# Attention in a pre-norm decoder layer: softmax sums turned in 32 by 32 blocks and inverted on VectorE, in place of TensorE's gathering and transposing products

## The chip, the cores and the metric

The kernel runs on one core of a Trainium2 chip. The metric is device time in microseconds (us) of one execution, as the median of several. The engines have queues of their own and meet at semaphores: PE (TensorE, matmuls; PEld its weight loads), DVE (VectorE), ACT (ScalarE), POOL (GpSimd) and SP (it issues most DMAs).

## What is computed

One decoder layer on x of 4 x 512 x 256: self-attention, cross-attention to a context of the same size, and a mixture of 8 experts, each with a layer norm ahead and a residual. Both attentions have 16 heads of 16 columns. The change touches the division by the softmax sums alone:

```python
scores = jnp.einsum('bhqd,bhkd->bhqk', q, k) / SCALING
att = jax.nn.softmax(scores, axis=-1)
out = jnp.einsum('bhal,bhlv->bhav', att, v)
out = jnp.transpose(out, (0, 2, 1, 3)).reshape(b, n, d)
out = out @ w_proj + b_proj
```

The cross-attention adds biases and a mask. The experts (a top-2 gate, four GELU networks and four spline networks) follow both attentions and take some 1390 us; nothing of them changes.

## The kernel before

`attention` (line 66) is called twice, first for self-attention (`cross` false, tile names with `s_`), then for cross-attention (`x_`). It works through 4 batches `b` of 512 queries and keys and, in each, 4 groups `g` of 4 heads. One such pair is a step, `step(b, g)`; step (0, 0) is straight code, a loop over b holds g = 1, 2, 3 and the next batch's g = 0, and the last batch's g = 1, 2, 3 are straight code again. Every engine walks the same steps in 8 units `u`, and what it does in a unit is written out by hand; nothing is planned at run time. A step holds three streams of work:

- **the next group's maxima.** TensorE writes 16 blocks of scores (128 queries x 512 keys, `scores`, line 574) into two PSUM banks in turn, and VectorE reduces each to its row maxima (`maximum`, lines 813 and 816). Score s waits for `max_ready` of maximum s-2. `SCORES_IN` gives how many stand in each unit: 3, 3, 3, 3, 2, 2, 0, 0. Numbered from 0, score 9 opens unit 3, score 12 unit 4 and score 14 unit 5. After maximum 15 VectorE splits the maxima in two parts (lines 821 and 823), and the item `M` hands them to the exponentials as further rows of Q.
- **this group's weighted values.** TensorE writes the scores again, keys on partitions (line 586; line 589 adds the mask in cross-attention), ScalarE takes exponentials (line 710), and `weighted_values` (line 599) multiplies them with V. V has a column of ones behind each head's 16 columns, so a head's 32 rows of the result hold 16 rows of values, the row of softmax sums (row `HD`), and zeros. ScalarE copies the [128, 512] result to `OT` (line 717, `o_out`).
- **items.** The rest of TensorE's work: transposes of the normalised input (`T`), projections (`K`, `Q`, `V`), their spreading by head (`KD`, `QD`), the mask turned (`MT`), the output projection (`OUT`). The function `items` lists which stand early or late in a unit. Items take two PSUM banks in turn, and each waits until the item two places ahead has been read.

Normalising the group before goes through two items. `SUM`, last in unit 2, takes the four heads' sums of each 128 queries to a row (line 549, `OT` times the constant `pick_sums`); VectorE inverts them (line 771) and repeats each 32 times (line 773). `R`, first in unit 4, turns the repeated inverses back, heads on partitions (line 555), and VectorE multiplies `OT` by them out of PSUM (line 776). GpSimd then splits `OT` in a high and a low part (lines 424 and 426), of which `OUT`, in units 6 and 7 of g = 0, makes the output projection. After the last step `END` runs `SUM`, `R` and `OUT` once more with nothing beside them.

On VectorE there stand further: the next batch's normalised tiles in g = 1 (line 227; one a unit, 8 in self-attention, 4 in cross-attention, of which the last releases the items `T`), the copies of `V` (line 767, in g = 2) and `MT` (line 769, in g = 3 and g = 0 of cross-attention). In self-attention GpSimd also splits the experts' weights (lines 1359 and 1362) in units 1, 2, 3 and 7.

Of the kernel before, what the change touches and what calls it, by code (L numbers as in the profile page):

```python
# [16 lines left out]
P = 128  # L17
# [48 lines left out]
def attention(nc, cross, X, psum, const, dram, load_constants=None, prepare_constants=None, store=None):  # L66
# [23 lines left out]
    def items(g, first=False, last=False):  # L90
# [17 lines left out]
        if not first:  # L108
            put(2, "SUM", -1 if g == 0 else 0, (g - 1) % HG, late=True)
            put(4, "R", -1 if g == 0 else 0, (g - 1) % HG)  # L110
# [36 lines left out]
    END = [("SUM", 0, HG - 1), ("R", 0, HG - 1), ("OUT", 0, 0), ("OUT", 0, 1)]  # L147
# [6 lines left out]
    with ExitStack() as ctx:  # L154
# [25 lines left out]
        inv_sums, inv_rows = sb("inv_sums", [P, TT, 4]), sb("inv_rows", [P, TT, 4, PAD])  # L180
# [16 lines left out]
        scoresT_ready, probs_ready, inverted = sem("scoresT_ready"), sem("probs_ready"), sem("inverted")  # L197
# [158 lines left out]
        with nc.Block() as block:  # L356
# [24 lines left out]
            def _(pool):  # L381
# [36 lines left out]
                def split_weighted(b, g, n):  # L418
# [3 lines left out]
                    wait_read(pool, n)  # L422
# [37 lines left out]
                def step(b, g, n, first, last):  # L460
                    for u, (early, late) in enumerate(items(g, first, last)):
# [8 lines left out]
                        if u == 5 and g == 3 and not last:  # L470
                            for v in range(3):
                                pool.wait_ge(av_ready, b * NT + 4 * v + 4)
                                place_values(b + 1, v)
                        if u == 5 and g == 0 and not first:
                            pool.wait_ge(av_ready, b * NT)
                            place_values(b, 3)
                        for item in early + late:
                            if item[0] == "R":
                                split_weighted(b + item[1], item[2], n)
                            elif item[0] in ("T", "K", "Q"):  # L480
                                low_part(item, b + 1, n)
# [5 lines left out]
                split_weighted(B - 1, HG - 1, next_item(n))  # L487
# [3 lines left out]
            def _(pe):  # L491
                ident, ident_b, ident_r = const["ident"], const["ident_b"], const["ident_r"]

                def item_products(item, b, n):
# [51 lines left out]
                    elif kind == "SUM":  # L546
                        pe.wait_ge(o_out, b * HG + i + 1)
                        for t in range(TT):
                            ins = pe.matmul(out[:, 4 * t:4 * t + 4], OT[:, i % 2, t * P:(t + 1) * P],
                                            const["pick_sums"], start=True, stop=True)  # L550
                    elif kind == "R":
                        for back in (1, 2):
                            wait_read(pe, (n[0], n[1] - back))
                        for t in range(TT):
# [1608 lines left out]
```

## Time and profile before

| | us |
|---|---|
| median of 3 runs (2263.91 to 2266.12) | 2264.91 |
| the profiled execution | 2270.82 |
| its span, first to last instruction | 2269.0 |
| self-attention, first full step to the last | about 60 to 412 |
| cross-attention, the same | about 483 to 863 |
| experts | about 880 to 2269 |

Times in the trace count from the span's start. The profile names a group of instructions by line, engine, operation and tiles (`out<-in`); "waits" puts an engine's idle time down to what ended it. Matmuls overlap each other, and the spans of their rows with them.

### The profile page before, as it was taken

Reading aid. Unit: us, or ns where it says so; the run is one execution under the profiler, and the core shown is the slowest. Engines: PE = TensorE matmul, PEld = TensorE weight load, DVE = VectorE, ACT = ScalarE, POOL = GpSimd, SP = SyncE. Lnnn points to the kernel's source line nnn. Section 1 sums busy time; section 2 is a strip of 40 time slices with the busy share of each in tenths; the row PEclk is TensorE's granted clock in tenths of the full one; section 3 lists DMA queues with packets and bytes.
Section 4 is the critical chain, followed back from the end, with each engine's and each line's share of the span. In section 5 each row is a group of like instructions: output and inputs, shape, how many; then the busy total and the mean of one; then the engine's idle time right before and its main releaser. Section 6 shows DMA issues by size and latency. Waiting matters only on the chain. (4 is left out here: it accounts for less than half of the span.)

```text
span 2269.0 us, 38262 instructions
## 1 busy us (share of the span) xinstructions
PE 2081.7 (92%) x12243; PEld 1640.3 (72%) x12280; DVE 1428.1 (63%) x2937; ACT 1128.8 (50%) x1606; POOL 664.3 (29%) x654
## 2 busy tenths in 40 slices
PE   4898989689999996889999979999999999999997
PEld 2565655455555554778888868888998889988887
DVE  8666656256656662767556636666677676776774
ACT  4665666446566652232222225445655456554554
POOL 3564454423232313346778400000001000000001
PEclk8999999789999997999999989999999999999998
DMA  2352535300000003832745869989999899998963
GB/s 101 122 164 93 164 111 166 118 19 29 1 28 0 0 1 111 234 118 90 220 147 162 263 237 420 361 343 373 373 376 363 345 370 376 375 366 344 369 251 112
DMA packets 160117, 465.97 MB, mean 205 GB/s; under 512 B 23779, under 2 KB 94178, under 8 KB 130736
## 3 DMA queue, kind: packets, MB, share of 16 engines
q1 hardware_dynamic: 153040, 457.95, 54.1%
q0 software_dynamic: 7008, 7.18, 1.7%
q8 instruction: 34, 0.56, 0.1%
q14 instruction: 35, 0.29, 0.0%
HBM read 379.65 MB, written 87.56 MB: 206 GB/s over the span
## 5 line engine op out<-in xcount | busy, mean ns | idle before, releaser
L1851 PE MATMUL psum<-k_w,k_basis_h 128*128 128x256 f32 (+1 forms) x3040 | 638.4, 308 | 17.3 <-DVE k_basis_l L1928 16.9
L1851 PEld LDWEIGHTS psum<-k_w,k_basis_h 128*128 128x128 f32 x3040 | 494.6, 192 | 51.0 <-DVE k_basis_l L1928 20.1
L1851 PE MATMUL psum<-k_w,k_basis_l 128*128 128x256 f32 (+1 forms) x1520 | 464.5, 306 | 0.0
L1820 ACT ACTIVATE k_square<-k_a,marks 128x1024 f32<-128x1024 f32 x152 | 173.7, 1143 | 389.7 <-DVE k_a L1947 299.1
L1798 POOL DMA_INDIRECT out<-k_Y,k_token x38 | 67.0, 1762 | 912.3 <-DVE k_Y L1995 826.9
L1851 PEld LDWEIGHTS psum<-k_w,k_basis_l 128*128 128x128 f32 x1520 | 291.9, 192 | 12.3
L1928 DVE SCALAR_TENSOR_TENSOR k_basis_l<-k_square,k_basis_h 128x1024 fp32r<-128x1024 f32 x228 | 279.6, 1226 | 7.8
L813 DVE CUSTOM_DVE_ANT_0 psum<-psum,x_mask_bias 128x512 f32<-128x512 f32 x256 | 176.2, 703 | 127.2 <-PE psum L574 122.4
L1823 ACT ACTIVATE k_square<-k_square 128x1024 f32<-128x1024 f32 x228 | 241.9, 1061 | 7.2
L816 DVE TENSOR_REDUCE s_neg_max<-psum 128x1 f32<-128x512 f32 x256 | 167.9, 686 | 95.4 <-PE psum L574 95.3
L1557 ACT ACTIVATE m_hidden<-psum,m_b 128x512 f32<-128x512 f32 x128 | 88.0, 688 | 277.5 <-PE psum L1499 264.3
L1925 DVE TENSOR_SCALAR k_basis_h<-k_square 128x1024 fp32r<-128x1024 f32 x228 | 157.8, 692 | 94.2 <-ACT k_square L1823 80.4
L1851 PE MATMUL psum<-first_w,k_basis_h 128*128 128x512 f32 x608 | 194.9, 401 | 12.7 <-DVE k_basis_l L1928 12.7
L1586 DVE CAST m_hid_h<-m_hidden 128x512 fp32r<-128x512 f32 x128 | 86.1, 673 | 145.7 <-ACT m_hidden L1557 143.6
L1362 POOL TENSOR_TENSOR c_low<-c_raw,c_high 128x512 fp32r<-128x512 f32 x128 | 167.5, 1309 | 23.6 <-POOL c_high L1359 22.8
L710 ACT ACTIVATE x_probsT<-psum 128x512 f32<-128x512 f32 x256 | 142.7, 598 | 63.0 <-PE psum L589 45.2
L710 ACT ACTIVATE s_probsT<-psum 128x512 f32<-128x512 f32 x256 | 140.7, 599 | 51.1 <-PE psum L586 49.8
L1511 PE MATMUL psum<-m_w_h,m_hid_h 128*128 128x256 f32 x512 | 147.0, 287 | 4.5 <-DVE X L1596 4.3
L1511 PE MATMUL psum<-m_w_h,m_hid_l 128*128 128x256 f32 x512 | 145.5, 284 | 0.0
L1511 PE MATMUL psum<-m_w_l,m_hid_h 128*128 128x256 f32 x512 | 145.4, 284 | 0.0
L1851 PEld LDWEIGHTS psum<-first_w,k_basis_h 128*128 128x128 f32 x608 | 114.9, 191 | 40.5 <-issue 13.3
L574 PE MATMUL psum<-KT,x_QT 128*128 128x512 f32 x256 | 118.7, 481 | 13.0 <-DVE x_neg_max L813 9.1
(306 smaller groups left out, 4010.2 us busy)
## 6 DMA issues: line engine op xcount, KB each, us to landing
k_w<-w_split SPq DMA_DIRECT2D x152, 1024.0 KB, 8.1
first_w<-w_split SPq DMA_DIRECT2D x38, 2048.0 KB, 7.9
k_w<-w_split SPq DMA_DIRECT2D x38, 2048.0 KB, 10.3
c_raw<-in_kan_sl_W SPq DMA_DIRECT2D x128, 256.0 KB, 3.8
w_split<-c_high SPq DMA_DIRECT2D x128, 256.0 KB, 2.5
w_split<-c_low SPq DMA_DIRECT2D x128, 256.0 KB, 3.0
listed<-d_blank SPq DMA_DIRECT2D x1, 8712.0 KB, 33.0
first_taken<-listed SPq DMA_DIRECT2D x19, 264.0 KB, 2.8
```

Source lines behind the costliest of these rows:

```text
L574: pe.matmul(psum[:, S_BANK + s % 2, :], QT[:, h // 2, t * P:(t + 1) * P], KT[:, h, :], start=True, stop=True).then_inc(scores_ready, 1)
L710: act.activation(probsT[:, t % 2, 2 * (u % 2) + i, :], psum[:, C_BANK + c % 3, :], ACT.Exp).then_inc(probs_ready, 1)
L813: ins = dve.tensor_tensor_reduce(out=bank, in0=bank, in1=mask_bias[:, s // 4, :], scale=-1.0, scalar=3e38, op0=ALU.add, op1=ALU.min, accum ...
L816: ins = dve.tensor_reduce(out, bank, AX_X, ALU.max, negate=True)
L1362: pool.tensor_tensor(low, raw, high.bitcast(F32), ALU.subtract).then_inc(self.low_ready, 1)
L1511: ins = pe.matmul(out, hid[:, f % 4, at], w[:, f, :],  start=(f == 0 and i == 0 and t % 2 == 0), stop=(f == FC - 1 and i == 2), skip_group ...
L1557: act.activation(hidden[:, f % 2, :], psum[:, f % UP_BANKS, :], ACT.Gelu, bias=b1[:, bass.ds(e, 1), f]).then_inc(gelu_ready, 1)
L1820: ins = act.activation(s, a1[:], ACT.Tanh, bias=const["grid"][:, u:u + 1])
L1823: act.activation(s, s, ACT.Square).then_inc(square_ready, 1)
L1851: ins = pe.matmul(o, x[:, r, q, at], w[:, part, q, :], start=(first and q == 0 and i == 0 and opens), stop=(last and q == 3 and i == 2), s ...
L1925: dve.tensor_scalar(basis_h[:, r], s, -1.0, None, ALU.add).then_inc(basis_high, 1)
L1928: dve.scalar_tensor_tensor(low, wide, 1.0, high.bitcast(F32), ALU.subtract, ALU.subtract).then_inc(basis_ready, 1)
```

## The change

Normalising leaves TensorE and PSUM. VectorE turns `OT` in blocks of 32 x 32 (four head rows by sixteen blocks), so that each head's sums stand in a column on 32 partitions; it inverts these 16 columns, spaced by 32; turns the inverses, each repeated 32 times, back in the same way; and multiplies `OT` by the result, both in SBUF. The four operations stand in unit 3, with one maximum behind each of the first three; in the last step and at the end they follow each other directly. The items `SUM` and `R` and the constant `pick_sums` go. GpSimd's split waits for the new semaphore `normed`, at the head of unit 4.

```diff
@@ items
-        if not first:
-            put(2, "SUM", -1 if g == 0 else 0, (g - 1) % HG, late=True)
-            put(4, "R", -1 if g == 0 else 0, (g - 1) % HG)
...
-    END = [("SUM", 0, HG - 1), ("R", 0, HG - 1), ("OUT", 0, 0), ("OUT", 0, 1)]
+    END = [("OUT", 0, 0), ("OUT", 0, 1)]
...
-        inv_sums, inv_rows = sb("inv_sums", [P, TT, 4]), sb("inv_rows", [P, TT, 4, PAD])
+        inv_sums, turned, inv_rows = sb("inv_sums", [P, S // PAD]), sb("turned", [P, S]), sb("inv_rows", [P, S])
@@ GpSimd
-                def split_weighted(b, g, n):
+                def split_weighted(b, g):
...
-                    wait_read(pool, n)
+                    pool.wait_ge(normed, b * HG + g + 1)
...
                         if u == 5 and g == 3 and not last:
+                            wait_read(pool, values)
...
+                        if u == 4 and not first:
+                            split_weighted(b - 1 if g == 0 else b, (g - 1) % HG)
                         for item in early + late:
-                            if item[0] == "R":
-                                split_weighted(b + item[1], item[2], n)
-                            elif item[0] in ("T", "K", "Q"):
+                            if item[0] in ("T", "K", "Q"):
@@ TensorE
-                    elif kind == "SUM":
-                        pe.wait_ge(o_out, b * HG + i + 1)
-                        for t in range(TT):
-                            ins = pe.matmul(out[:, 4 * t:4 * t + 4], OT[:, i % 2, t * P:(t + 1) * P],
-                                            const["pick_sums"], start=True, stop=True)
-                    elif kind == "R":
-                        for back in (1, 2):
-                            wait_read(pe, (n[0], n[1] - back))
-                        for t in range(TT):
-                            ins = pe.matmul(out[:, t * P:(t + 1) * P], inv_rows[:, t].rearrange("p j d -> p (j d)"),
-                                            ident, start=True, stop=True)
@@ VectorE
-                    elif kind == "SUM":
-                        dve.reciprocal(inv_sums[:].rearrange("p t j -> p (t j)"), src[:, 0:4 * TT]).then_inc(inverted, 1)
-                        dve.wait_ge(inverted, b * HG + i + 1)
-                        ins = dve.tensor_copy(inv_rows[:], inv_sums[:].unsqueeze(3).to_broadcast([P, TT, 4, PAD]))
-                    elif kind == "R":
-                        o = OT[:, i % 2, :]
-                        ins = dve.tensor_tensor(o, o, src, ALU.mult)
...
+                def normalise(b, g, part):
+                    at, o = b * HG + g + 1, OT[:, g % 2, :]
+                    if part == 0:
+                        dve.wait_ge(o_out, at)
+                        dve.transpose(turned[:], o).then_inc(sums_turned, 1)
+                    elif part == 1:
+                        dve.wait_ge(sums_turned, at)
+                        dve.reciprocal(inv_sums[:], turned[:].rearrange("p (b c) -> p b c", c=PAD)[:, :, HD]).then_inc(inverted, 1)
+                    elif part == 2:
+                        dve.wait_ge(inverted, at)
+                        dve.transpose(inv_rows[:], inv_sums[:].unsqueeze(2).to_broadcast([P, S // PAD, PAD])).then_inc(spread, 1)
+                    else:
+                        dve.wait_ge(spread, at)
+                        dve.tensor_tensor(o, o, inv_rows[:], ALU.mult).then_inc(normed, 1)
...
+                        if u == 3 and not first:
+                            for part in range(4):
+                                normalise(b - 1 if g == 0 else b, (g - 1) % HG, part)
+                                if part < SCORES_IN[u] and not (last and ahead):
+                                    maximum(b + ahead, group, s)
+                                    s += 1
...
+                for part in range(4):
+                    normalise(B - 1, HG - 1, part)
                 for item in END:
```

Where the instructions stand is shown for step (3, 2) of self-attention, the last that still has scores; it is straight code, so rows that repeat are merged. On VectorE before, lines 816, 771, 773 and 776 are the maxima, the reciprocal, the repeating copy and the multiply:

```order
L816 TENSOR_REDUCE s_neg_max<-psum 128x1 x9
L771 RECIPROCAL s_inv_sums<-psum 128x16
L773 COPY s_inv_rows<-s_inv_sums 128x512
L816 TENSOR_REDUCE s_neg_max<-psum 128x1 x5
L776 TENSOR_TENSOR s_OT<-s_OT,psum 128x512
L816 TENSOR_REDUCE s_neg_max<-psum 128x1 x2
```

On VectorE in the changed kernel at the same place (its line numbers are other ones: 798 the maxima, 812 and 818 the transposes, 815 the reciprocal, 821 the multiply):

```order
L798 TENSOR_REDUCE s_neg_max<-psum 128x1 x9
L812 STREAM_TRANSPOSE s_turned<-s_OT 128x512
L798 TENSOR_REDUCE s_neg_max<-psum 128x1
L815 RECIPROCAL s_inv_sums<-s_turned 128x16
L798 TENSOR_REDUCE s_neg_max<-psum 128x1
L818 STREAM_TRANSPOSE s_inv_rows<-s_inv_sums 128x512
L798 TENSOR_REDUCE s_neg_max<-psum 128x1
L821 TENSOR_TENSOR s_OT<-s_OT,s_inv_rows 128x512
L798 TENSOR_REDUCE s_neg_max<-psum 128x1 x4
```

The multiply stood behind maximum 13 and stands now ahead of maximum 12; four operations stand between maxima 8 and 12 where there were two.

On TensorE before, from score 8 (the first row) to score 13 (line 574; 586 are the scores with keys on partitions, 599 the weighted values, 549 `SUM`, 555 `R`):

```order
L574 MATMUL psum<-KT,s_QT 128x512
L549 MATMUL psum<-marks,s_OT 128x4 x4
L574 MATMUL psum<-KT,s_QT 128x512
L586 MATMUL psum<-s_QT,KT 128x512
L574 MATMUL psum<-KT,s_QT 128x512
L586 MATMUL psum<-s_QT,KT 128x512
L599 MATMUL psum<-s_probsT,V 32x512 x4
L574 MATMUL psum<-KT,s_QT 128x512 x2
L586 MATMUL psum<-s_QT,KT 128x512
L555 MATMUL psum<-ident,s_inv_rows 128x128 x4
L574 MATMUL psum<-KT,s_QT 128x512
```

On TensorE in the changed kernel, the same stretch (563 the scores, 575 those with keys on partitions, 588 the weighted values):

```order
L563 MATMUL psum<-KT,s_QT 128x512 x2
L575 MATMUL psum<-s_QT,KT 128x512
L563 MATMUL psum<-KT,s_QT 128x512
L575 MATMUL psum<-s_QT,KT 128x512
L588 MATMUL psum<-s_probsT,V 32x512 x4
L563 MATMUL psum<-KT,s_QT 128x512 x2
L575 MATMUL psum<-s_QT,KT 128x512
L563 MATMUL psum<-KT,s_QT 128x512
```

Scores 8 and 9 now follow each other directly, and between scores 12 and 13 one product is left.

## Rows read from the trace of the kernel before

**Rows 1.** busy us in cross-attention: PE, PEld, DVE, ACT, POOL; PEclk, DMA

```profile
483.00:863.00 380.00, 365.68 (x2006) 210.82 (x2043) 222.95 (x603) 237.03 (x417) 93.36 (x81) 1.00 0.03 9
```

**Rows 2.** weight loads in time, cross-attention: start us, us, engine, line, operation

```profile
560.44 1.09 PEld L549 LDWEIGHTS psum<-marks,x_OT 128*128 128x128 f32 x8
...
561.36 0.32 PEld L539 LDWEIGHTS psum<-ident_b,x_mask_bias 128*128 128x128 bf16 x4
...
565.04 1.09 PEld L555 LDWEIGHTS psum<-ident,x_inv_rows 128*128 128x128 f32 x8
...
566.04 0.19 PEld L574 LDWEIGHTS psum<-KT,x_QT 128*128 128x128 f32 x1
```

**Rows 3.** waits, self- then cross-attention: us in total, times, longest

```profile
PE psum L574 <- DVE s_neg_max L816: 6.0, 20, 0.4
...
PE psum L574 <- DVE x_neg_max L813: 6.1, 19, 0.5
...
PE psum L564 <- POOL s_OT_l L426: 6.0, 4, 3.0
...
POOL s_OT_h L424 <- DVE s_OT L776: 77.5, 15, 14.4
```

**Rows 4.** four lines of VectorE: ns min/median/max, first and last start, forms

```profile
L816 DVE TENSOR_REDUCE s_neg_max<-psum x256: 671/690/693, 44.1 to 397.5; 128x1 f32<-128x512 f32 x128
...
L1588 DVE TENSOR_TENSOR m_hid_l<-m_hidden,m_hid_h x128: 691/693/1705, 904.8 to 1319.3; 128x512 fp32r<-128x512 f32 x128
...
L773 DVE COPY s_inv_rows<-s_inv_sums x16: 426/427/1471, 85.9 to 417.0; 128x512 f32<-128x512 f32 x16
...
L1928 DVE SCALAR_TENSOR_TENSOR k_basis_l<-k_square,k_basis_h x228: 1224/1226/1289, 1330.8 to 2249.5; 128x1024 fp32r<-128x1024 f32 x114
```

**Rows 5.** timeline, cross-attention, g = 3: maximum 8, mask copy, score 14

```profile
561.02 0.70 DVE L813 CUSTOM_DVE_ANT_0 psum<-psum,x_mask_bias 128x512 f32<-128x512 f32 x1
...
562.29 0.41 DVE L769 COPY x_mask_biasT<-psum 128x512 bf16<-128x512 bf16 x1
...
567.05 0.48 PE L574 MATMUL psum<-KT,x_QT 128*128 128x512 f32 x1
```

**Rows 6.** timeline, self-attention, g = 0: maxima 5 to 8, splitting, score 14, multiply

```profile
250.76 2.57 DVE L816 TENSOR_REDUCE s_neg_max<-psum 128x1 f32<-128x512 f32 x4 [0.97 <-PE psum L574]
...
256.74 1.29 POOL L1362 TENSOR_TENSOR c_low<-c_raw,c_high 128x512 fp32r<-128x512 f32 x1 [0.18 <-POOL c_high L1359]
...
257.51 0.40 PE L574 MATMUL psum<-KT,s_QT 128*128 128x512 f32 x1
...
258.09 0.68 DVE L776 TENSOR_TENSOR s_OT<-s_OT,psum 128x512 f32<-128x512 f32 x1
```

**Rows 7.** timeline, self-attention, g = 1: maxima 6 to 8, a tile, score 14, turning

```profile
276.49 1.96 DVE L816 TENSOR_REDUCE s_neg_max<-psum 128x1 f32<-128x512 f32 x3
...
278.37 0.41 DVE L227 TENSOR_SCALAR s_X<-X,s_moments,s_inverse 128x256 f32 x1
...
282.66 0.50 PE L574 MATMUL psum<-KT,s_QT 128*128 128x512 f32 x1
...
288.33 0.66 PE L507 MATMUL psum<-ident,s_Z 128*128 128x128 f32 x4 [3.00 <-DVE s_Z L227]
```

**Rows 8.** timeline, self-attention, g = 2: maxima 5 to 8, scores 13 and 14

```profile
207.47 2.57 DVE L816 TENSOR_REDUCE s_neg_max<-psum 128x1 f32<-128x512 f32 x4 [0.96 <-PE psum L574]
...
214.64 0.48 PE L574 MATMUL psum<-KT,s_QT 128*128 128x512 f32 x1
...
216.60 0.39 PE L574 MATMUL psum<-KT,s_QT 128*128 128x512 f32 x1
```

**Rows 9.** timeline, end of self-attention: ScalarE's copy, reciprocal, multiply

```profile
414.95 0.58 ACT L717 COPY s_OT<-psum 128x512 f32<-128x512 f32 x1 [1.19 <-PE psum L599]
...
416.75 0.26 DVE L771 RECIPROCAL s_inv_sums<-psum 128x16 f32<-128x16 f32 x1 [6.55 <-PE psum L549]
...
418.74 0.69 DVE L776 TENSOR_TENSOR s_OT<-s_OT,psum 128x512 f32<-128x512 f32 x1 [1.27 <-PE psum L555]
```

More of the change, by code:

```diff
@@ L196, in attention @@
         scores_ready, max_ready, max_split = sem("scores_ready"), sem("max_ready"), sem("max_split")
-        scoresT_ready, probs_ready, inverted = sem("scoresT_ready"), sem("probs_ready"), sem("inverted")
+        scoresT_ready, probs_ready = sem("scoresT_ready"), sem("probs_ready")
+        sums_turned, inverted, spread, normed = sem("sums_turned"), sem("inverted"), sem("spread"), sem("normed")
         av_ready, o_out, norm_step = sem("av_ready"), sem("o_out"), sem("norm_step")
@@ L460, in step @@
                 def step(b, g, n, first, last):
+                    values = (n[0], n[1] - 3)
                     for u, (early, late) in enumerate(items(g, first, last)):
@@ L486, in _ @@
                 n = sections(pool, prepare, step)
-                split_weighted(B - 1, HG - 1, next_item(n))
+                split_weighted(B - 1, HG - 1)
                 pool.wait_ge(norm_step, 2 * HG * B + 2)
@@ L754, in read_item @@
                     b = b + ahead
-                    if kind not in ("V", "MT", "SUM", "R", "OUT"):
+                    if kind not in ("V", "MT", "OUT"):
                         return
@@ L842, in step @@
                     for u, (early, late) in enumerate(items(g, first, last)):
-                        if not (last and ahead):
+                        if u == 3 and not first:
[4 more added lines that the diff above has]
+                                    s += 1
+                        elif not (last and ahead):
                             for _ in range(SCORES_IN[u]):
@@ L846, in step @@
                                 s += 1
+                        if not (last and ahead):
                             if g == 1 and not last and normed < LN * TT:
@@ L2045, in constants_on_host @@
     marks = np.zeros((P, 80), np.float32)
-    marks[np.arange(4) * PAD + HD, 24 + np.arange(4)] = 1
     for j in range(4):
@@ L2085, in build @@
         const = {"ident": ident[:], "ident_b": ident_b[:], "select_max": marks[:, 0:4], "keep_head": marks[:, 4:6],
-                 "experts": marks[:, 8:16], "signs": marks[:, 16:24], "pick_sums": marks[:, 24:28],
+                 "experts": marks[:, 8:16], "signs": marks[:, 16:24],
                  "grid": marks[:, 28:36], "regions": marks[:, 36:40], "numbers": marks[:, 40:40 + GROUPS + 1],
```

## The prediction, made before the changed kernel ran

> **What bounds the kernel now.** I read the views in this order: busy time by stretch, the order of the program on each engine, the waits of TensorE, and the timelines of single groups. The change touches only the two attentions: self-attention, about 60 to 412 us, and cross-attention, about 483 to 863 us. Each is a row of 16 steps, `step(b, g)`, and in 14 of them, the first and the last left out, three streams run side by side: the weighted values of this group of heads, the 16 score products and 16 maxima of the next group, and the normalising of the previous group, which is what changes. I number scores and maxima 0 to 15.
>
> By the matmul rows TensorE looks full in cross-attention: 365.68 of 380 us, at a granted clock of 1.00 [rows 1]. Taken at its word, every product removed would come back as time. The same row says 210.82 us, 55%, for weight loads, of which each product has its own: nearly half of the time none is loaded, so the busy time of matmuls hides waiting. The Trainium skill (Trainium Kernel Development and Optimization, Performance Expectations, "Reading a trace") says the same: matmul busy time is a bad metric because matmuls are pipelined. By the busy row the change would be worth some 60 us; by the load row less, and how much less the waits must tell.
>
> The waits name VectorE. Score s may be written only when maximum s-2 has been read, since there are two score banks; TensorE's products wait for maxima 20 and 19 times [rows 3]. The waits are short because the products to be removed stand where TensorE would otherwise wait: the gathering product lies right behind score 8, when VectorE still has maxima 7 and 8 to do, and the turning product right behind score 12. So the question in each step is not how much TensorE work goes, but when VectorE lets score 14, the last that a maximum holds up, go.
>
> **What goes.** The gathering takes TensorE 0.92 us (560.44 to 561.36) and the turning 1.00 us (565.04 to 566.04) [rows 2]; 32 times 1.9 us is 61 us of products. On VectorE a reciprocal of 0.26 [rows 9], a copy of 0.43 [rows 4] and a multiply from PSUM of 0.68 us [rows 6] go. Dropping the constant, the two items and their bank turns, the new semaphores, and TensorE's freed waits cost nothing. GpSimd's split moves to the head of unit 4 and waits for VectorE instead of an item; in cross-attention it is idle there, in self-attention it has waited for the multiply 15 times, 77.5 us in all [rows 3], so it comes early and nothing queues behind it. The added wait for the values before `place_values` is for copies that VectorE has made earlier in the same step.
>
> **What comes on VectorE.** A transpose of 128x512, a strided reciprocal, a transpose of a broadcast, and a multiply of two SBUF tiles, between maxima 8 and 12, each behind one maximum. The multiply has a row: 0.69 us undisturbed [rows 4]. The reciprocal keeps 0.26 us. No row shows a transpose. Below, the nearest row is the copy of 128x512, 0.43 us; above, the 128x1024 operation, 1.23 us, which is what 512 elements moved twice would take. I take 0.69 us, the row of the maxima, which read 512 elements once, one after the other [rows 4]. The Trainium skill (VectorE: DVE Perf Modes, The three transpose paths) gives 311 ns for 128x128 bf16; an estimate from it, with the 384 further columns at the rate of the maxima's row, is 0.71 us, and the sum below would be worse by under 1 us by it.
>
> Operations that follow each other without waiting start about 0.08 us before the one in front ends (four maxima take 2.57 us [rows 6]), so a step costs 0.61 (transpose), 0.65 (maximum), 0.18 (reciprocal), 0.65, 0.61, 0.65, 0.61 (multiply), 0.69: **4.65 us from the end of maximum 8 to the end of maximum 12**, and score 14 can't start before. Maximum 11 ends after 3.39 us, and score 13 can't start before that. The first transpose waits for ScalarE's copy of the sums, as the gathering product does now, and that one starts 1.2 us earlier, before maximum 8 (560.44 against 561.72 [rows 2, 5]), so it should not wait. Against score 14 as it starts now:
>
> - Cross, g = 3: maximum 8 ends 561.72; the copy of the turned mask (0.41, so 0.33) comes first; 561.72 + 0.33 + 4.65 = 566.70 against 567.05: 0.3 us won [rows 5]. g = 0 and g = 1 carry a like load on VectorE (the mask copy; two normalising tiles of 0.33) and have less TensorE work behind score 13: I take them as level.
> - Self, g = 0: maximum 8 ends 253.33; 257.98 against 257.51: 0.5 us lost [rows 6]. But `OUT` in this step waits for GpSimd, 3.0 us in three steps [rows 3], and the multiply ends earlier: 253.33 + 3.35 = 256.68 in place of 258.09. GpSimd itself is busy until 258.03, so some 0.5 us net is won. g = 3: the same half us lost, with no such wait.
> - Self, g = 1: maximum 8 ends 278.45; with two tiles, 283.76 against 282.66, 1.1 lost. It is not the term: TensorE sits 3.00 us further on waiting for the last normalised tile [rows 7], and that comes later by the added VectorE work, 0.95 us, less the gaps it fills, about 0.4.
> - Self, g = 2: the value products stand behind score 13, so VectorE isn't late. Score 13 could go at 210.04 + 3.39 = 213.43 in place of 214.64: 1.2 us won [rows 8]. Cross, g = 2: I take the same.
> - Last step of each attention: no scores are left, so the products count. Cross 2.0 us; self, where ScalarE's exponentials are nearly as long, 1.0.
> - Ends: from ScalarE's copy (415.53) to the multiply's end (419.43) are 3.90 us [rows 9]; the four operations bare, 0.69 + 0.26 + 0.69 + 0.69, are 2.33, and I round up to 2.5 for handing on: 1.4 us won, twice.
>
> **Contention.** A two-tile operation of VectorE that takes 0.69 us has been listed with up to 1.71 [rows 4]. In self-attention GpSimd starts its weight splitting of 1.29 us at 256.74, right where the multiply would start (256.68) [rows 6]; I charge 1.5 us for all such steps.
>
> **Sum.** Self: -1.5 (g 0, three times), +1.2 (g 1), -3.6 (g 2), +1.5 (g 3), +1.0 (the last batch's g 1 and 2, half a us lost each), -1.0 (last step), +1.5 (contention): -0.9. Cross: -3.6 (g 2), -0.9 (g 3), -2.0 (last step): -6.5. Ends: -2.8. Together -10.2: the profiled execution (2270.82 us, its span 2269.0) would take 2260.6; it was 5.9 us above the median, 2264.9, from which it is **2255 us**. So of 61 us of products taken off TensorE about 50 turn into waiting for maxima.
>
> **Rivals.**
> A, TensorE is the bound after all: VectorE keeps up, and all products come back, 30 x 1.92 + 2.8 = 60 us: 2205. For it, the busy row; against it, in self g = 0 score 14 starts 4.18 us after maximum 8 (257.51 - 253.33) and would have to start at 2.3, while four maxima alone take 2.57 [rows 6].
> B, the transposes move four-byte elements at half rate: 1.23 us each, 1.07 us more per step in the 22 steps where VectorE sets score 14 (28 less the six of g = 2), +24 us: 2279, slower. It ends on the slower side from about 1.0 us per transpose: the forecast's 10 us and the 4.5 us that 0.2% is are then used up (14.5 / 44 = 0.33 over 0.69). For it, no row shows a transpose; against it, nothing in the rows asks two passes. At the low price, 0.43, the time would be 2244.
> C, the multiply fights GpSimd. Half of 1.28 us in 14 self steps, 9 us, eats the gain: 2264, no difference. For it, the 1.71 us row; against it, GpSimd's 77.5 us of waiting for the multiply in self-attention [rows 3]. The Trainium skill (SBUF — State Buffer, Who interferes with whom) says that a VectorE operation with two SBUF inputs contends with a GpSimd one that reads SBUF; by that rule the trace agrees for two-tile operations, and the multiply before, with one input in PSUM, was free of it.
>
> **How the numbers follow.** Forecast 0.55, A 0.07, B 0.18, C 0.20. A measurement of this kernel tells 0.2%, 4.5 us, from no change. The forecast's own spread (0.3 us per step over 28 steps, 2247 to 2263) puts nearly nine tenths of it beyond that: faster 0.55 x 0.88 + 0.07 = 0.55; no difference 0.55 x 0.12 + 0.20 x 0.8 + 0.02 = 0.25; slower 0.20. The range goes from the low price of a transpose, 2244, to most of B, 2276; A and the rest of B stay out.
>
> **What would show it.** The transposes' rows: 0.69 us decides between forecast and B. Score 14 against the end of maximum 8: 4.7 us in self g 0 means that VectorE sets the pace; under 3 means A. TensorE's waits for maxima should grow from 12 to tens of us, with the two products gone from its rows. Multiplies over 1 us in self-attention mean C. Wrong would be: an unshown price (a hold between a transpose and its neighbours), or lost half us in self-attention that ScalarE's waits swallow.

## The result, and the profile after

The changed kernel takes **2239.7 us** (2237.5 to 2241.0, four executions) against 2264.7: a ratio of 0.9888, 95% interval 0.9871 to 0.9905. It is faster, as forecast, but by 25 us instead of 10, and the time lies below the range (2244 to 2276). The profiled execution took 2240.95 us, its span 2239.1.

First the rows that the prediction named as its tests. VectorE's lines of the changed kernel (ns min/median/max, first and last start): 812 and 818 are the two transposes, 821 the multiply, 803 the small copy that splits the maxima behind maximum 15.

```profile
L812 DVE STREAM_TRANSPOSE s_turned<-s_OT x16: 701/702/712, 85.1 to 403.0; 128x512 f32<-128x512 f32 x16
L818 DVE STREAM_TRANSPOSE x_inv_rows<-x_inv_sums x16: 704/705/711, 497.4 to 839.6; 128x512 f32<-128x512 f32 x16
L821 DVE TENSOR_TENSOR s_OT<-s_OT,s_inv_rows x16: 665/669/1599, 88.2 to 404.8; 128x512 f32<-128x512 f32 x16
L803 DVE CAST max_cols<-s_neg_max x16: 174/326/583, 56.5 to 387.0; 128x16 fp32r<-128x16 f32 x16
```

A transpose takes 0.70 us, where 0.69 was taken; a source repeated 32 times costs nothing extra (L818 against L812). Rival B is out. The estimate of 0.71 us from the Trainium skill (VectorE: DVE Perf Modes, The three transpose paths) agrees too.

The timeline of a step with g = 0 in self-attention, the place of [rows 6] (start us, us, engine, line, operation, and in brackets the idle time before it): maxima 5 to 8, the multiply, maxima 12 to 14, score 14.

```profile
244.31 2.57 DVE L798 TENSOR_REDUCE s_neg_max<-psum 128x1 f32<-128x512 f32 x4 [0.97 <-PE psum L563]
...
249.90 0.96 DVE L821 TENSOR_TENSOR s_OT<-s_OT,s_inv_rows 128x512 f32<-128x512 f32 x1
250.78 1.96 DVE L798 TENSOR_REDUCE s_neg_max<-psum 128x1 f32<-128x512 f32 x3
...
251.51 0.50 PE L563 MATMUL psum<-KT,s_QT 128*128 128x512 f32 x1 [0.76 <-DVE s_neg_max L798]
```

Maximum 8 ends at 246.88 and score 14 starts 4.63 us later; the forecast had 4.65, rival A under 3. Score 14 waits for VectorE, so the mechanism was seen rightly. That the number fits so closely is luck: the multiply here took 0.96 us beside GpSimd, and in the steps with g = 3, where it took 0.67, score 14 starts 4.34 us after maximum 8. In cross-attention with g = 3 it is 4.84. The waits (total us, times, longest; self-attention, then cross-attention from the third row), against [rows 3]:

```profile
PE psum L563 <- DVE s_neg_max L798: 19.4, 52, 0.8
PE psum L507 <- DVE s_Z L225: 5.3, 3, 2.0
...
PE psum L563 <- DVE x_neg_max L795: 12.6, 43, 0.5
```

Waits of TensorE's products for maxima grow from 12.1 to 32.0 us, "tens of us" as forecast. `OUT` no longer waits for GpSimd in the steps with g = 0 (it does at the end of each attention, 5.5 us), and the turning of the next batch's tiles waits 2.0 us at the longest instead of 3.0 [rows 7].

TensorE's busy time in cross-attention, as [rows 1] (PE, PEld, DVE, ACT, POOL, PEclk):

```profile
468.00:838.00 370.00, 350.17 (x1784) 182.72 (x1813) 223.72 (x616) 237.85 (x419) 94.09 (x81) 1.00 0.03 9
```

The matmul row still says 95%; weight loads fell from 55% to 49%.

The end of self-attention, as [rows 9]:

```profile
402.40 0.59 ACT L706 COPY s_OT<-psum 128x512 f32<-128x512 f32 x1 [1.19 <-PE psum L588]
403.02 0.71 DVE L812 STREAM_TRANSPOSE s_turned<-s_OT 128x512 f32<-128x512 f32 x1 [5.70 <-ACT s_OT L706]
403.77 0.25 DVE L815 RECIPROCAL s_inv_sums<-s_turned 128x16 f32<-128x16 f32 x1
404.06 0.71 DVE L818 STREAM_TRANSPOSE s_inv_rows<-s_inv_sums 128x512 f32<-128x512 f32 x1
404.80 0.69 DVE L821 TENSOR_TENSOR s_OT<-s_OT,s_inv_rows 128x512 f32<-128x512 f32 x1
```

From the copy's end to the multiply's end are 2.50 us, the forecast's 2.5 to the digit.

So where do 15 us more come from? I compare step by step: a step's length is the time from the start of one group's maximum 0 to that of the next. In cross-attention of the changed kernel, for a step with g = 3:

```profile
634.09 0.70 DVE L795 CUSTOM_DVE_ANT_0 psum<-psum,x_mask_bias 128x512 f32<-128x512 f32 x1 [3.72 <-PE psum L563]
...
658.38 0.70 DVE L795 CUSTOM_DVE_ANT_0 psum<-psum,x_mask_bias 128x512 f32<-128x512 f32 x1 [4.55 <-PE psum L563]
```

24.29 us. Since the first profile of before was 5.9 us above the median, both kernels ran once more for a second profile.

> The kernel before, unchanged, for a second profile: the first one was taken in an execution 5.9 us above the median, at a clock of 0.961. If the clock is what made the first profile of before slow, this one is near 2263 us at 0.966 or more, its steps with g = 3 in self-attention take 21.0 us again and those with g = 2 in cross-attention 26.65 us, and what the steps differ by from the changed kernel is then the gain without the clock.

> The changed kernel, unchanged, for a second profile on the same chip: 2238 us, step times within 0.1 us of the first profile wherever the granted clock is 1.00.

They took 2263.73 us (clock 0.962) and 2241.16 us (0.967). The expectation for before holds in part: its time is the lower one, but at no higher clock, the steps with g = 2 in cross-attention take 26.65 us again, but those with g = 3 in self-attention 21.90 and not 21.0. Mean step lengths in these two, and in three of the kernels below (us; three steps each of g = 0 to 3, and the stretch from the last group's maximum 0 to the last copy of weighted values, which holds the last batch's g = 2 and the last step):

| step | before | changed | one turn more | products back | behind the maxima |
|---|---|---|---|---|---|
| self g = 0 | 25.31 | 25.01 | 27.90 | 24.98 | 25.03 |
| self g = 1 | 24.51 | 24.00 | 25.67 | 23.97 | 22.20 |
| self g = 2 | 24.03 | 22.74 | 23.55 | 23.87 | 23.07 |
| self g = 3 | 21.90 | 21.28 | 21.87 | 21.45 | 20.55 |
| self, last stretch | 31.18 | 28.98 | 31.01 | 29.78 | 28.32 |
| cross g = 0 | 27.82 | 27.61 | 30.47 | 28.01 | 27.62 |
| cross g = 1 | 22.94 | 22.60 | 24.42 | 22.81 | 22.09 |
| cross g = 2 | 26.65 | 25.24 | 25.61 | 26.32 | 25.24 |
| cross g = 3 | 25.11 | 24.28 | 24.89 | 24.75 | 23.91 |
| cross, last stretch | 34.56 | 32.68 | 33.02 | 34.63 | 32.29 |

In the first profiles the changed kernel's means are within 0.1 us of these, and so are those of before in cross-attention. In self-attention the kernel before varies: its first profile has 26.3, 24.3, 24.6 and 21.3 us for g = 0 to 3, of which more below. Single steps with g = 1 lie between 23.3 and 25.2 us in both kernels, so their means are known to no better than half a us; the clock goes with it, as shown below.

### The profile page after: what moved, and what is told of

It is laid out like the page before. It is cut to its first block and busy times, and to the rows that moved or that the text cites. A ratio compares the mean times of both kernels' runs of the same rounds, so it can differ in the third digit from the quotient of the medians.

```text
span 2239.1 us, 37137 instructions
## 1 busy us (share of the span) xinstructions
PE 2036.0 (91%) x11737; PEld 1570.4 (70%) x11768; DVE 1432.8 (64%) x2969; ACT 1127.3 (50%) x1606; POOL 664.4 (30%) x654
## 5 line engine op out<-in xcount | busy, mean ns | idle before, releaser
L563 PE MATMUL psum<-KT,s_QT 128*128 128x512 f32 x256 | 115.2, 466 | 32.6 <-DVE s_neg_max L798 26.9
```

The lines of the kernel that those rows point to most:

```text
L563: pe.matmul(psum[:, S_BANK + s % 2, :], QT[:, h // 2, t * P:(t + 1) * P], KT[:, h, :], start=True, stop=True).then_inc(scores_ready, 1)
```

## The experiments

**One transpose more.** VectorE turns the sums twice:

```diff
                     if part == 0:
                         dve.wait_ge(o_out, at)
+                        if extra:
+                            dve.transpose(inv_rows[:], o).then_inc(extra_turned, 1)
                         dve.transpose(turned[:], o).then_inc(sums_turned, 1)
...
+                        if extra:
+                            dve.wait_ge(extra_turned, at)
```

> The changed kernel with one transpose more: right behind maximum 8 VectorE turns the same 128x512 once into a buffer that is written over later, 0.70 us by the row of the changed kernel, about 0.62 more on the way from maximum 8 to score 14, in 28 steps (the last step of each attention and the two ends are as they were). Theory (VectorE sets score 14 in the steps with g = 0, 1 and 3, TensorE in those with g = 2): 20 to 22 steps times 0.62 is 12 to 14 us, so 2252 (2248 to 2256). Rival (TensorE's own products have become the bound): 0 to 2 us, 2240 to 2242.

2271.1 us, ratio 1.0031 (1.0016 to 1.0046): 32 us more than the changed kernel, slower than before, and far outside both expectations. The table takes it apart. In the steps with g = 3 it costs 0.59 and 0.61 us, just what was put in: there VectorE sets the pace, rival A is out. With g = 2 in cross-attention it costs 0.37: TensorE covers some. The rest has other causes. In self-attention the three steps with g = 0 grew by 2.9 us each. The multiply, put off by the transpose, starts there just after GpSimd's operation with two inputs in place of before it, and took 1.62 to 1.77 us instead of 0.78 to 0.96. TensorE then stands 1.57 us for score 14, and behind this wait its granted clock was 0.50 (1.2 of 2.4 GHz) from 261.86 to 265.27 us, with products of 0.63 us that take 0.39 in the changed kernel:

```profile
259.49 1.27 POOL L1373 TENSOR_TENSOR c_low<-c_raw,c_high 128x512 fp32r<-128x512 f32 x1 [0.18 <-POOL c_high L1370]
259.54 1.77 DVE L826 TENSOR_TENSOR s_OT<-s_OT,s_inv_rows 128x512 f32<-128x512 f32 x1
...
261.97 0.80 PE L564 MATMUL psum<-KT,s_QT 128*128 128x512 f32 x1 [1.57 <-DVE s_neg_max L799]
262.56 0.63 PE L576 MATMUL psum<-s_QT,KT 128*128 128x512 f32 x1
```

Of the 2.9 us, 1.45 are there when score 14 starts (the transpose and the longer multiply), the other half comes behind it, where the clock is low. So rival C's collision is real, and in the changed kernel the multiply starts about half a us ahead of it. And in cross-attention two steps with g = 0 took 31.5 us in place of 27.7. Their end in the timeline, at the turn of the loop over batches:

```profile
612.58 0.70 DVE L796 CUSTOM_DVE_ANT_0 psum<-psum,x_mask_bias 128x512 f32<-128x512 f32 x1 [3.06 <-issue]
```

VectorE stands 3.06 us for nothing that it waits for in the program. The queue that loads instructions shows what for, and two of its packets start within this wait, at 609.36 and 610.19 us (packets, MB, share of 16 engines; cross-attention of this kernel, then of the changed one):

```profile
q14 instruction: 18, 0.15, 0.1%
```

```profile
q14 instruction: 8, 0.07, 0.1%
```

**The products back.** TensorE does the eight products again, out of constants, and waits for nobody:

```diff
+        if not first:
+            put(2, "SUM", -1 if g == 0 else 0, (g - 1) % HG, late=True)
+            put(4, "R", -1 if g == 0 else 0, (g - 1) % HG)
...
+                    elif kind == "SUM":
+                        for t in range(TT):
+                            ins = pe.matmul(out[:, 4 * t:4 * t + 4], ident, const["keep_four"], start=True, stop=True)
+                    elif kind == "R":
+                        for t in range(TT):
+                            ins = pe.matmul(out[:, t * P:(t + 1) * P], ident, ident, start=True, stop=True)
                     ins.then_inc(item_ready, 1)
+                    if kind in ("SUM", "R"):
+                        pe.sem_inc(item_read[n[1] % 2], 1)
```

> The changed kernel with TensorE's eight products back where the gathering and turning products stood, in the item banks, in all 30 steps that had them: four of 4 columns and four of 128 columns, float32, out of constants; nobody reads them and TensorE gives the bank back itself, so they cost TensorE 0.92 + 1.00 us a step and wait for nothing. The two ends are as in the changed kernel. Theory (they fill waits for maxima): only the six steps with g = 2 and the two last steps have TensorE as the bound, 8 x 1.9 = 15 us at most, so 2252 (2246 to 2256). Rival (TensorE was the bound): 30 x 1.9 = 57 us, 2290 and more. If the time comes out at or above 2260, the gain of 25 us is the products' own, and not that of waits that went with them.

2253.5 us, ratio 0.9958 (0.9943 to 0.9974): 16 us more than the changed kernel (0.9958 less 0.9888, times 2264.7); the steps alone add up to 13. So of 57.6 us of products (30 times 1.92) some 42 to 44 are hidden, and rival A is out a second time. The total is where the theory had it. But the products are not hidden where the forecast had them: beside g = 2 (1.1 us a step) and the last stretches (0.8 and 2.0), each step of cross-attention pays for them, 0.47 with g = 3, 0.40 with g = 0, 0.21 with g = 1.

**The bank held.** Only the turning of the item banks is as it was:

```diff
+        if not first:
+            put(2, "SUM", -1 if g == 0 else 0, (g - 1) % HG, late=True)
+            put(4, "R", -1 if g == 0 else 0, (g - 1) % HG)
...
+                    elif kind in ("SUM", "R"):
+                        ins = pe.matmul(out[:, 0:4], ident_b, ident_b[:, 0:4], start=True, stop=True)
...
+                    if kind == "R":
+                        if at is not None:
+                            dve.wait_ge(max_ready, at)
+                        dve.sem_inc(item_read[n[1] % 2], 1)
+                        return
```

> The changed kernel with only the turning of the item banks as it was: the two items are back, each as one bfloat16 product of 4 columns that nobody reads; the first gives its bank back at once, the second's bank is given back by VectorE when maximum 13 is done, as its multiply did before (0.7 us later still there). TensorE waits for it before the second item behind it. Theory (the bank that VectorE held is a term of the gain that the prediction left out): 0.3 to 0.9 us in the steps of cross-attention, 4 to 10 us in all, 2244 to 2250. Rival (the bank turns are free, as the prediction had them): 0 to 2 us, 2240 to 2242.

2246.1 us, ratio 0.9918 (0.9902 to 0.9935), 6.8 us more than the changed kernel, right in what the theory expected, and yet no proof of it: here too VectorE stands 3.1 us at two loop turns, with 18 packets of instructions. The steps tell: g = 3 in cross-attention grew by 0.13 us (24.28 to 24.41), g = 2 by 0.02. Given back when maximum 13 is done, the bank costs next to nothing. Before, it was given back by the multiply behind that, 0.7 us later, and there the item behind it did wait. Its weight load in the second profile of before, g = 3, and the same item with the products back, where TensorE gives the bank back itself:

```profile
666.50 0.19 PEld L534 LDWEIGHTS psum<-x_base_h,select 128*128 128x128 f32 x1 [0.41 <-DVE x_OT L776]
```

```profile
657.68 0.58 PE L537 MATMUL psum<-x_base_h,select 128*128 128x512 f32 x1
```

Up to this item TensorE's rows of the two steps agree within 0.02 us; behind it they are 0.34 to 0.36 us apart to the end of the step. So the 0.36 us by which that step is shorter with the products back than before (25.11 to 24.75) is this wait.

**GpSimd's split put off:**

```diff
                         if u == 4 and not first:
+                            if not (last and g == HG - 1):
+                                ahead, group = divmod(g + 1, HG)
+                                pool.wait_ge(max_ready, (b + ahead) * (SCORES * HG) + SCORES * group + 14)
                             split_weighted(b - 1 if g == 0 else b, (g - 1) % HG)
```

> The changed kernel with GpSimd's splitting of the normalised values put off until maximum 13 is done, about where it began before the change, in 28 steps. Theory (the earlier splitting is worth something: the output products of g = 0 no longer wait for it, 3 x 1 us, and in g = 1 of self-attention it no longer meets VectorE's copy of the maxima, 3 x 0.8 us): 3 to 6 us, 2243 to 2246. Rival (it is hidden): 0 to 2 us.

2237.5 us, ratio 0.9879 (0.9863 to 0.9896): no difference, the theory falls. The small copy of the maxima did become longer beside GpSimd (median 0.59 us where it was 0.33), but no step did. The split began there 0.4 us earlier than before the change, where the copy took 0.98 us, so the last 0.4 us of that copy were not tried; and with g = 2 the split began as in the changed kernel, so nothing was tried there.

**Normalising behind the maxima**, as a version that might beat both:

```diff
...
+                        if u == 6 and g > 1 and not (last and ahead):
+                            for part in range(4):
+                                normalise(b, g - 1, part)
-                        if u == 3 and not first:
+                        if u == 3 and not first and (g == 0 or (last and ahead)):
...
+                    if g == 1:
+                        for part in range(4):
+                            normalise(b, 0, part)
```

> The changed kernel with the four operations of normalising moved out from between maxima 8 and 12, in the steps with g = 1, 2 and 3: behind maximum 15 in g = 2 and 3, at the end of the step in g = 1, and GpSimd's splitting behind them; g = 0, the last steps and the ends stay. Theory (VectorE holds score 14 in g = 1 and 3): four maxima alone take 2.6 us where the chain took 4.65, TensorE gets score 14 up to 2.0 us earlier; one transpose more cost 0.6 us in these steps, so taking out 2.0 us brings at least 0.6 and at most 2.0 us in each of 14 steps: 9 to 28 us, with something else coming late next, so I take 12: 2226 (2214 to 2231). Rival (VectorE and TensorE are level there, and TensorE takes over at once): 0 to 3 us, 2235 to 2238.

2230.3 us, ratio 0.9859 (0.9827 to 0.9891), by the ratios 6 to 7 us below the changed kernel. The intervals of the two overlap; their steps differ by 12 us, of which 6 with g = 1 in self-attention. The time lies in the theory's range, below the rival's. With g = 3, 2.0 us less on VectorE bring 0.73 us in self- and 0.37 in cross-attention. So VectorE held TensorE back by no more than that: with the chain gone, TensorE itself is late next. What this kernel's TensorE waits for in g = 1 of self-attention is a tile:

```profile
PE psum L511 <- DVE s_Z L225: 5.0, 3, 1.7
```

**Two tiles in each early unit** besides:

```diff
-                            if g == 1 and not last and normed < LN * TT:
+                            while g == 1 and not last and normed < min(LN * TT, LN * (u + 1)):
```

> The kernel with normalising behind the maxima, and in self-attention's steps with g = 1 two tiles of the normalised input in each of the units 0 to 3 in place of one in each of 0 to 7. In the kernel with normalising behind the maxima TensorE there waits 2.8 us (12.9 to 15.7 us of the step) for the last tile, which VectorE does behind maximum 15. Theory (that wait is the end of VectorE's row and nothing else): up to 2.8 us in each of three steps, less what the tiles cost among the early maxima, 0.3 to 0.6 each: 5 to 8 us, 2222 to 2226. Rival (the tiles among the early maxima make scores 5 to 11 as late as the last tile was): 0, 2230.

2225.9 us, ratio 0.9848 (0.9822 to 0.9875), the fastest of all and as the theory had it. The wait for the tile is gone from the trace, and the granted clock now stays at 1.00 through self-attention; these steps take 21.17 us where they took 22.20 (changed kernel: 24.00), those behind them 22.38 instead of 23.07, 5 us in six steps. The intervals of the two kernels overlap, so it is the step lengths that show it.

**The loop's turn.** Two kernels stood 3 us there. Is it their work, or the length of VectorE's loop?

```diff
                         dve.sem_inc(const["vector_waited"], 1)
+                        if cross and i == 0:
+                            for _ in range(8):
+                                dve.sem_inc(const["vector_waited"], 1)
```

> The changed kernel with eight instructions more in VectorE's loop of cross-attention that only add to a semaphore which nobody waits for, where VectorE has nothing to do (behind the addition of the first output product's result). It leaves nothing out and touches no path. The two kernels that were slower than their steps explain (one transpose more; the bank held) have four operations or waits more per turn of this loop, and both show VectorE standing 3.06 us at the loop's turn with instructions being loaded. Theory (the length of VectorE's loop does it): 3.1 us at each of two turns and 0 to 3 us of clock behind it, 2243 to 2247. Rival (the transposes or the bank did it): 0 to 0.5 us, 2237 to 2239.

2234.2 us, ratio 0.9868 (0.9839 to 0.9897), 8 packets, steps as in the changed kernel: the theory of the length alone falls. (That it is below the rival's 2237 too lies in the experts, 7 us shorter in its profile.) Then the same with twelve more ahead of the loop:

```diff
+                    if cross:
+                        for _ in range(12):
+                            dve.sem_inc(const["vector_waited"], 1)
```

> The kernel with eight idle instructions in VectorE's loop of cross-attention, and twelve more of them ahead of that loop, so that the loop is about as long and begins about as far along VectorE's program as in the kernel with one transpose more; the work is that of the changed kernel. Theory (where the loop lies and how long it is decide whether it has to be loaded again at each turn): VectorE stands 3 us at each of two turns with some nine packets of instructions more than in the changed kernel, and the time rises by 6 us and more. Rival (something that the transpose or the held bank did itself): no such wait, eight packets, 2234 to 2240.

One execution, 2239.4 us at a clock of 0.969. The wait is back, with the work of the changed kernel: VectorE's waits without a releaser and the packets, in cross-attention.

```profile
DVE psum L798 <- issue: 7.2, 4, 3.2
```

```profile
q14 instruction: 17, 0.14, 0.1%
```

In the changed kernel the first of these rows is 1.1 us in all and 0.4 at the longest. Two steps with g = 0 took 30.9 and 31.1 us, not 27.7. So the wait needs neither the transposes nor the bank: it came with moving the loop in VectorE's program, at the same length (342 records of VectorE in one turn, here and in the kernel with eight alone, as with one transpose more and with the bank held). (Its time as a whole does not stand out, since the experts took some 8 us less in that execution; the steps are the measure here.) The Trainium skill (Runtime: NRT & Kernel Launch, Instruction fetch mechanics) says that a branch taken to a place outside the pages that are loaded waits for a load; the packets agree. The page gives no price; where the edge lies no run here settled, and each of the two kernels was profiled once.

## Why the prediction was right in direction and wrong in size

Right: that VectorE's chain sets score 14, the transposes' 0.69, the ends (1.4 us twice, measured 1.4 twice), and that most of the products' 61 us turn into waiting. The chain's 4.65 us, from maximum 8 to the end of maximum 12, was measured as 4.73 in cross-attention and 4.28 in self-attention with an undisturbed multiply. The prediction's other estimate for a transpose, 0.71 us, is not worked out as it says: at the rate of the maxima's row 384 further columns take 0.52 us and not the 0.40 that were added, which follow from the 0.54 us between the rows of 512 and of 1024 elements [rows 4]. Of the two that had to be beaten, A needed 57 us from the products and got 16, B needed 1.23 us for a transpose and got 0.70. C's collision cost the multiply about what was charged (0.8 to 1.0 us in three steps and once 1.6), but it stands nowhere in the step lengths: with the products back the multiply took 0.7 us with g = 0, and the step is as long (24.98, 25.01). With one transpose more it stands there, as shown above.

Term by term (us; second profiles, the ends from the first):

| term | predicted | measured |
|---|---|---|
| self g = 0 | -1.5 | -0.9 |
| self g = 1, all four | +1.7 | -1.8 |
| self g = 2 | -3.6 | -3.9 |
| self g = 3 | +1.5 | -1.9 |
| self, last stretch | -0.5 | -2.2 |
| contention | +1.5 | in the rows above |
| cross g = 0 and g = 1 | 0 | -1.8 |
| cross g = 2 | -3.6 | -4.2 |
| cross g = 3 | -0.9 | -2.5 |
| cross, last stretch | -2.0 | -1.9 |
| ends | -2.8 | -2.8 |
| sum | -10.2 | -23.9 |

In the second profile of before the ends took 4.23 and 4.80 us instead of 3.88, since the granted clock was at half its speed in them (from 416.3 and from 863.4 us). By the first profiles the five rows of self-attention would be -3.7 (one step of before took 28.3 us), -1.0, -5.6, 0.0 and -1.8, those of cross-attention within 0.3 of the table's, and the sum -25.5: the sum holds within 2 us, its parts in self-attention less so.

In self-attention 5.2 us of losses had been charged (1.2 and 1.5 with g = 1 and 3, 1.0 in the last batch, 1.5 for contention), and no row there came out a loss, in either profile. Three steps of the working failed.

**First, the work that goes was priced at its undisturbed duration, the work that comes with a surcharge.** By size this is the smallest of the three (1.4 us at most). I charged 1.5 us for a new multiply beside GpSimd, and let the old copy of the inverses count 0.43 us, although its own row in [rows 4] shows a maximum of 1.471. In self-attention with g = 3 that was the more frequent case. The copy and GpSimd's operation beside it, in the first profile of before, and in the second:

```profile
232.49 0.43 DVE L773 COPY s_inv_rows<-s_inv_sums 128x512 f32<-128x512 f32 x1
...
232.53 1.53 POOL L1362 TENSOR_TENSOR c_low<-c_raw,c_high 128x512 fp32r<-128x512 f32 x1 [0.18 <-POOL c_high L1359]
```

```profile
229.18 1.28 POOL L1362 TENSOR_TENSOR c_low<-c_raw,c_high 128x512 fp32r<-128x512 f32 x1 [0.18 <-POOL c_high L1359]
...
229.32 1.44 DVE L773 COPY s_inv_rows<-s_inv_sums 128x512 f32<-128x512 f32 x1
```

Here whoever starts first is undisturbed, and the other takes 1.0 to 1.1 or 0.25 us longer. Six such steps are in the two profiles of before: twice the copy took 0.43 us and the step 21.0; four times 1.44 to 1.53 and 21.8 to 22.0. The step of the changed kernel (21.28) is 0.3 us worse than the 21.0 that I had read, and 0.6 better than the length that was more frequent. The Trainium skill (SBUF — State Buffer, Who interferes with whom) says of a copy that it can take ports that VectorE shares with GpSimd, if its operands allow that mode, and that whoever issues first holds them for the whole instruction; the trace agrees. The prediction quoted that section for the multiply that comes, and did not turn it on the copy that goes. The transposes, from SBUF to SBUF as well, were not longer beside GpSimd (0.69 to 0.71 in all 64).

**Second, "hidden" was taken as all or nothing.** Where VectorE holds score 14, I let the products cost nothing. But with g = 3 the chain ends only 0.4 to 0.7 us later than TensorE would be by itself (normalising behind the maxima shows it), and it starts with maximum 8, while the step also has scores before and items behind it. Of the three this weighs most: some 4 us of products on top of those that the forecast counted, and the larger part of the losses charged. The products back show 0.2 to 0.5 us of them on the path in each step of cross-attention that I called level or VectorE's, together some 4 us with self-attention's. The lost half us that I charged to self-attention hung on the same picture and on the chain's 4.65 us. With g = 3 it came, as 0.16 at score 14 (11.70 us of the step, 11.54 before with the undisturbed copy) and 0.3 in the step. With g = 1 the changed kernel gives no sign of it: there TensorE goes on when the last tile is there, and turned the first 0.2 us earlier in two of the three steps (17.0 and 17.1 us in place of 17.2 and 17.3), 0.5 us later in the first.

**Third, the bank turns and TensorE's freed waits were put at nothing.** In cross-attention with g = 3 the item behind `R` waited 0.41 us for the multiply; 0.36 of it was in the step. With g = 2 a like 0.33 us went (26.65 to 26.32 with the products back): there `R` also waited until the item right in front of it had been read, as the code demands for the sake of the inverses, which were ready at 11.1 us of the step. ScalarE had read that item at 14.36, and `R`'s weight load started at 14.42; out of constants, without that wait, it started at 14.02.

**The clock** gave a little more. By a line through 25 executions of the kernel before, the time falls by 1.0 us for each 0.001 of mean granted clock, with much scatter (2256.4 to 2261.5 us at 0.969), and by 0.6 to 1.7 where the three sets of executions are taken apart. The mean was 0.966 there and 0.968 in 13 executions with the changed kernel's steps: about 2 us of the 25 by this line, which no experiment tested. With one turn more the mean was 0.962; in its profile the further low stretches lie in the two attentions, whose step lengths hold them already, and the experts were no longer than the changed kernel's (1398 and 1401 us). In self-attention of the second profiles (PE, PEld, DVE, ACT, POOL busy, then PEclk; before, changed):

```profile
60.00:412.00 352.00, 322.14 (x1728) 195.21 (x1732) 222.10 (x363) 229.54 (x407) 191.56 (x198) 0.98 0.43 139
```

```profile
60.00:402.00 342.00, 303.62 (x1488) 164.88 (x1492) 221.42 (x378) 228.49 (x407) 193.37 (x198) 0.99 0.44 143
```

No experiment moved the clock alone, but the steps with g = 1 of self-attention show where it came in. Each fall there lies at or shortly behind a place where TensorE stood: 3.0 us for the last tile in the kernel before, 2.0 for that tile or 0.8 to 1.3 elsewhere in the changed one. In the two profiles of each kernel these steps sort by how long the granted clock was then at half speed (1.2 of 2.4 GHz): not at all, 23.3 and 23.4 us (changed); 3.4 us long, 23.8 to 23.9 (before) and 23.6 to 23.7 (changed); 6.8 us, 24.8 (before) and 25.0 to 25.2 (changed); 10.2 us, 25.2 (before). At an equal clock the two kernels are within 0.4 us of each other there, either way, so the gain in this row is mostly clock and not the tile. Open is 1.4 us of self-attention's last stretch that went with the items but not with the products (31.18 to 29.78).

So, by what was taken away: 13 to 16 us of products on the path (by the steps and by the totals), 2.8 at the ends, 1.4 of copies beside GpSimd (three times the 0.45 us between 21.90 and 21.45 with the products back; less where the copy comes first more often, as in the first profile), 2.1 of waits of and behind `R` in cross-attention, and about 2 of clock by the line, which overlaps with the others. The products were put back by experiment; the copies and the waits are read from traces and were not tried alone.

## What to carry to other kernels

Price what a change removes as carefully as what it adds: read the maximum of its row, see what runs beside it when it is long, and look at a second profile, since a step may have two lengths. Where two engines wait for each other in turn, as here, work taken off one came back in part in nearly every step, so "hidden" needs the lead of the other engine as a number, which one experiment that moves the work away gives. And judge an experiment by the lengths of its steps before its total: two of these totals held more of other things (loading of instructions, a collision with GpSimd, the clock behind a wait) than of what was tried.

## What the runs showed of the hardware that I had not expected

- A loop of VectorE can cost 3.0 to 3.2 us at a turn, with 17 or 18 packets of instructions loaded in place of 8, or nothing, by where it lies in the program: twelve idle instructions ahead of the loop (with eight in it) brought it on, the eight alone didn't; one profile of each.
- A copy of 128x512 from SBUF to SBUF takes 0.43 us alone and 1.44 to 1.53 us when GpSimd has just started an operation with two inputs; when the copy is first, GpSimd's takes 1.53 instead of 1.28. A transpose of the same size takes 0.70 us in either case.
- A copy of 128x16, 0.17 us alone, took 0.9 to 2.3 us beside GpSimd in the second profile of before, and 0.17 to 0.58 us in the changed kernel; lengthening it from 0.33 to 0.59 moved no step. The 2.3 us (g = 2) did not go away: in the changed kernel the operation behind the copy, of the same size, takes them (2.32 to 2.35 us).
- A multiply that starts 0.05 us behind GpSimd's operation with two inputs took 1.77 us, one that starts half a us ahead of it 0.92.
